# Perceiver layer on one core: query projection and streamed cross attention in one block, with the first tiles in other PSUM banks

### Which function is being tuned?

```python
x = x + xattn(layernorm(x), ctx, ...)      # 512 queries, 2 x 8192 keys (the context stands twice)
x = x + attn(layernorm(x), ...)
x = x + ffn(layernorm(x), ...)             # top 2 of 8 experts

# xattn, 16 heads of 32
q = query @ wq.T + bq
k = concat([ctx, ctx]) @ wk.T + bk
v = concat([ctx, ctx]) @ wv.T + bv
attn = softmax(q k^T / sqrt(32))
out = (attn v) @ out_proj.T + out_bias
```

### Which lines change?

`project_queries` and `attend_stream` each collect their five engine programs in a `Stage`, and `run_on` opens one block in which every engine runs the first program and then the second. The semaphores of the query projection are held until both are done. The first four tiles of chunk 0 go to other banks: three to the halves of `s[0]` and `s[1]`, which are the banks of `pq_turn`, and the last to `o`, a bank of `pq_proj`, ahead of which TensorE waits until VectorE has read three of the projected query tiles. The first scores wait for two value tiles where they waited for three, and the first outputs wait for the third.

```diff
-def project_queries(nc, ctx, opened, u, ...
+def project_queries(nc, ctx, held, opened, u, ...
-    sem = lambda n: ctx.enter_context(nc.semaphore(u + n))
+    sem = lambda n: held.enter_context(nc.semaphore(u + n))
...
+    a.q_lo_ready = lo_ready
...
-def attend_stream(nc, ctx, c_dram, ...
+def attend_stream(nc, ctx, opened, c_dram, ...
...
-    first_banks = [proj[:, :], o[:, :], s[0][:, 0:NQ], s[0][:, NQ:2 * NQ]]
+    first_banks = [s[0][:, 0:NQ], s[0][:, NQ:2 * NQ], s[1][:, 0:NQ], o[:, :]]
...
-    with nc.Block() as block:
+    with opened() as block:
...
                 if n == 0 and step == 0:
-                    pe.wait_ge(v_ready, len(FIRST) - 1)
+                    pe.wait_ge(v_ready, len(FIRST) - 2)
...
-                if g == 0:
+                if n == 0 and step == 0:
+                    pe.wait_ge(v_ready, len(FIRST) - 1)
+                elif g == 0:
                     pe.wait_ge(v_ready, KT * n + t + 1)
...
-            for output, bank in zip(FIRST, first_banks):
+            for k, (output, bank) in enumerate(zip(FIRST, first_banks)):
+                if k == len(FIRST) - 1:
+                    pe.wait_ge(a.q_lo_ready, NG - 1)
                 project(*output, bank)
...
+def run_on(nc, first, then):
+    with nc.Block() as block:
+        @block.sync
+        def _(sp):
+            first.programs["sync"](sp)
+            then.programs["sync"](sp)
...
+                first, stream = Stage(nc), Stage(nc)
                 with ExitStack() as s:
-                    project_queries(nc, s, nc.Block, "", ET, ...
+                    project_queries(nc, s, near, first, "", ET, ...
                 with ExitStack() as s:
-                    attend_stream(nc, s, ctx_t, o_acc, ...
+                    attend_stream(nc, s, stream, ctx_t, o_acc, ...
+                    run_on(nc, first, stream)
```

More of the change, by code:

```diff
@@ L171, in split_chunk_low, with project_queries @@
                             ALU.subtract).then_inc(a.c_lo_ready, parts)
-def project_queries(nc, ctx, opened, u, parts, x_dram, c_dram, w_in, b_in, b_cols, x_sb, ident, a, idle):
+def project_queries(nc, ctx, held, opened, u, parts, x_dram, c_dram, w_in, b_in, b_cols, x_sb, ident, a, idle):
     sb = lambda n, s, d=F32: ctx.enter_context(nc.sbuf_tensor(u + n, s, d))
-    sem = lambda n: ctx.enter_context(nc.semaphore(u + n))
+    sem = lambda n: held.enter_context(nc.semaphore(u + n))
     wq = sb("pq_wq", [P, ET, E])
@@ L278, in _, with attend_stream @@
                                      bias=bq[:, g:g + 1]).then_inc(hi_ready, 1)
-def attend_stream(nc, ctx, c_dram, o_acc, p_sum, a, late, late_dram, slots_dram, acc_dram, blanked):
+def attend_stream(nc, ctx, opened, c_dram, o_acc, p_sum, a, late, late_dram, slots_dram, acc_dram, blanked):
     sb = lambda n, s, d=F32: ctx.enter_context(nc.sbuf_tensor(f"as_{n}", s, d))
@@ L1382, in scalar, with _ @@
         self.programs["scalar"] = program
+def run_on(nc, first, then):
[4 more added lines that the diff above has]
+            then.programs["sync"](sp)
+        @block.gpsimd
+        def _(pool):
+            first.programs["gpsimd"](pool)
+            then.programs["gpsimd"](pool)
+        @block.vector
+        def _(dve):
+            first.programs["vector"](dve)
+            then.programs["vector"](dve)
+        @block.tensor
+        def _(pe):
+            first.programs["tensor"](pe)
+            then.programs["tensor"](pe)
+        @block.scalar
+        def _(act):
+            first.programs["scalar"](act)
+            then.programs["scalar"](act)
 def run_stages(nc, experts, stored, landed, stages, again, met):
@@ L2124, in any_path @@
                     a.c = [keep(f"c{b}", [P, ET, CH], F32, stream) for b in range(2)]
-                    project_queries(nc, s, stage(), "any_", 1, x, ctx_t, xw_in, xb_in, xb_cols, x_sb, ident, a, None)
+                    project_queries(nc, s, s, stage(), "any_", 1, x, ctx_t, xw_in, xb_in, xb_cols, x_sb, ident, a, None)
                 with ExitStack() as s:
@@ L2192, in perceiver_layer @@
                 a.c_hi, a.c_lo = ([keep(f"as_c_{n}0", [P, ET, CH], F32R, near)] for n in ("hi", "lo"))
+                first, stream = Stage(nc), Stage(nc)
                 with ExitStack() as s:
-                    project_queries(nc, s, nc.Block, "", ET, x, ctx_t, xw_in, xb_in, xb_cols, x_sb, ident, a, idle)
+                    project_queries(nc, s, near, first, "", ET, x, ctx_t, xw_in, xb_in, xb_cols, x_sb, ident, a, idle)
                 with ExitStack() as s:
-                    attend_stream(nc, s, ctx_t, o_acc, p_sum, a, [t[:] for t in late], late_dram, slots_dram, acc_dram, blanked)
+                    attend_stream(nc, s, stream, ctx_t, o_acc, p_sum, a, [t[:] for t in late], late_dram, slots_dram, acc_dram, blanked)
+                    run_on(nc, first, stream)
             with ExitStack() as s:
```

### Where does the old version spend its time?

One profiled execution on the slowest core, in us unless ns is written; L12 is line 12 of the kernel. 1 busy time (PEld: TensorE's weight loads), 2 busy tenths in 40 slices (PEclk: granted clock), 3 DMA queues, 4 the chain that ended last, 5 costly groups with the idle time before them and its releaser, 6 DMA issues. The chain is left out here.

```text
span 1270.5 us, 22842 instructions
## 1 busy us (share of the span) xinstructions
PE 1230.9 (97%) x9374; PEld 720.3 (57%) x9374; DVE 968.1 (76%) x851; ACT 826.8 (65%) x1086; POOL 146.5 (12%) x124
## 2 busy tenths in 40 slices
PE   7999999999999999999999999998897999999997
PEld 5555555555555555555555555553365777777774
DVE  6377777877777777777787777879766788888884
ACT  4676767777677777777767767667314666666662
POOL 0110101001010010100101001000002311111112
PEclk9999999999999999999999999999998899999999
DMA  5511001010010100101011010003160888777771
GB/s 188 178 35 34 14 22 34 1 34 9 26 34 2 34 4 32 34 1 34 1 34 34 1 34 1 1 2 117 36 232 6 277 281 262 251 270 250 252 247 58
DMA packets 56379, 107.91 MB, mean 85 GB/s; under 512 B 5874, under 2 KB 6002, under 8 KB 56272
## 3 DMA queue, kind: packets, MB, share of 16 engines
q1 hardware_dynamic: 53568, 101.55, 23.4%
q0 software_dynamic: 2720, 5.09, 1.7%
HBM read 95.57 MB, written 12.14 MB: 85 GB/s over the span
## 5 line engine op out<-in xcount | busy, mean ns | idle before, releaser
L527 DVE TENSOR_TENSOR p_sum<-p_sum,as_p 128x2048 f32<-128x2048 f32 x252 | 577.0, 2290 | 184.3 <-ACT as_p L494 183.5
L494 ACT ACTIVATE as_p<-as_s 128x1024 f32<-128x1024 f32 x512 | 496.2, 1022 | 122.0 <-PE as_s L423 122.0
L438 PE MATMUL as_o<-as_p,as_v 128*32 128x512 f32 x2048 | 247.1, 599 | 1.6 <-DVE o_acc L535 1.4
L375 POOL TENSOR_TENSOR as_c_lo<-as_c,as_c_hi 128x512 fp32r<-128x512 f32 x60 | 78.7, 1313 | 686.9 <-ACT as_c_hi L486 686.9
L423 PEld LDWEIGHTS as_s<-as_q_hi,as_k_hi 32*128 32x128 f32 x1024 | 49.3, 181 | 159.4 <-issue 146.8
L423 PE MATMUL as_s<-as_q_hi,as_k_hi 32*128 32x512 f32 x1024 | 129.4, 494 | 4.4 <-ACT as_p L494 3.6
L438 PEld LDWEIGHTS as_o<-as_p,as_v 128*32 128x32 f32 x2048 | 53.0, 109 | 125.0 <-issue 121.0
L423 PE MATMUL as_s<-as_q_lo,as_k_hi 32*128 32x512 f32 x1024 | 104.1, 391 | 0.0
L423 PE MATMUL as_s<-as_q_hi,as_k_lo 32*128 32x512 f32 x1024 | 103.8, 390 | 0.0
L1223 ACT ACTIVATE se_h<-se_ht,se_b_cur 128x128 f32<-128x128 f32 x128 | 36.6, 369 | 80.0 <-PE se_ht L1120 80.0
L478 ACT ACTIVATE as_k_hi<-as_proj,as_bk 128x512 fp32r<-128x512 f32 x63 | 43.5, 690 | 59.7 <-PE as_proj L404 59.7
(11 more groups left out here) (263 smaller groups left out, 1600.6 us busy)
## 6 DMA issues: line engine op xcount, KB each, us to landing
ei_wi<-w_in SPq DMA_DIRECT2D x32, 1024.0 KB, 5.3
ei_wo<-w_out SPq DMA_DIRECT2D x32, 1024.0 KB, 7.4
as_c<-ctx_t SPq DMA_DIRECT2D x16, 1024.0 KB, 5.2
slots_scratch<-as_zeros SPq DMA_DIRECT2D x10, 256.0 KB, 5.8
acc_scratch<-as_zeros SPq DMA_DIRECT2D x10, 256.0 KB, 5.6
pq_w<-xw_in SPq DMA_DIRECT2D x1, 2048.0 KB, 11.2
se_tokens<-slots_scratch SPq DMA_DIRECT2D x7, 256.0 KB, 7.4
x_sb<-x SPq DMA_DIRECT2D x4, 256.0 KB, 3.1
```

Of the source, the lines that this page charges most:

```text
L375: nc.gpsimd.tensor_tensor(c_lo[b][:, d, :], c[:, d, :], c_hi[b][:, d, :].bitcast(F32), ALU.subtract).then_inc(c_lo_ready, 1)
L438: last = nc.tensor.matmul(o[j * D:(j + 1) * D, :], v[b][:, t, feats], p[step % PR][:, j * NQ:(j + 1) * NQ], start=(t == 0), stop=(t == KT ...
L494: nc.scalar.activation(p[step % PR][:, pair * 2 * NQ:(pair + 1) * 2 * NQ], s[r][:, :], ACT.Exp, scale=SCALE).then_inc(p_ready[step % PR], 1)
L527: nc.vector.tensor_tensor(sums, sums, p[step % PR][:, :], ALU.add).then_inc(p_summed[step % PR], 1)
```

### How long did it take before?

| | |
|---|---|
| median of the runs | 1273.29 us |
| profiled execution, its own time | 1272.22 us |
| its span in the trace | 1270.5 us |
| mean granted TensorE clock | 0.991 |
| TensorE (PE) busy | 1230.9 us, 97% |
| VectorE (DVE) busy | 968.1 us, 76% |
| ScalarE (ACT) busy | 826.8 us, 65% |
| GpSimd (POOL) busy | 146.5 us, 12% |

### Did it help?

About level: a run takes 0.22% less time than it did.

The changed kernel takes 1270.64 us, the median of 20 runs (1268.51 to 1276.64), against 1274.25 us for the kernel before in 20 runs beside them. The ratio is 0.9978, with a 95% interval of 0.9967 to 0.9988: 2.8 us less, between 1.5 and 4.2 us (the two medians are 3.6 us apart). Two later comparisons gave 0.9963 (0.9946 to 0.9981) and 0.9979 (0.9963 to 0.9995), 4.7 and 2.7 us.

What follows compares the result with a forecast made beforehand. The prediction took TensorE to set the pace and summed 1.83 + 1.64 + 0.78 = 4.25 us off 1273.29 us, forecasting 1269.1 us, 8 times in 10 between 1266.8 and 1271.8 us.

Steps and rivals of the forecast that it cites:

- no change beyond 0.5%: Whole kernel: the time stays within 0.5% of the kernel before, chance 0.87; faster by more 0.10, slower by more 0.03.
- case in which the clock falls anyway: Opening: the granted clock still falls though the pause between the stages is gone, giving 1270.7 us.
- The pause between the stages: Before the first chunk matmul: TensorE's wait, released only by the jump to the next block, shrinks to nothing, 1.83 us.
- The 0.78 us of the first scores: First scores: they run under ScalarE's copy of the last value tile, now in the output bank, saving 0.78 us.
- That ScalarE had room: Before the next key tile: ScalarE idled 0.91 us, so it can take the shift from copying before it exponentiates.
- the second term of the sum: Four groups of matmuls from 27.44 to 32.80: the clock fall behind the pause goes with it, 1.64 us.
- The case that the second fall, near 50 us, goes as well: Near 50 us: the second clock fall also disappears, another 1.6 us off, giving 1267.5 us.
- a gain at the start reaches the end unreduced: First scores to 960 us: TensorE waits only 3.6 us on ScalarE, so opening gains or losses last to the end.
- The forecast way to a slower kernel: Scores and copies in new order: TensorE stops twice more for ScalarE, 1.9 us each plus 1.64 us clock falls, about 1276 us.

### Why was the prediction right, and which term was mis-sized?

The main cause of the measured outcome is that two waits of TensorE are gone, the pause of 1.83 us between the two stages and the wait of 0.78 us ahead of the first scores, in a kernel whose attention stage runs at TensorE's pace. From the start of the last query group to the third pair of scores it took 21.82 us before, with the clock fall there taken out, and 18.98 us after: 2.84 us. The measured gain is 2.8 us (ratio 0.9978, interval 1.5 to 4.2 us), and 4.7 and 2.7 us in two further comparisons; estimated at equal granted clock, it is 2.6 to 3.5 us. The prediction was 1269.1 us, with 1266.8 to 1271.8 as its range and no change beyond 0.5% as the likeliest case; the time is 1270.64 us. Its own sum was 4.25 us, of which about a third did not come. Its case in which the clock falls anyway gave 1270.7 us, almost the median; that it is so close is in part luck, since the kernel before took 1274.25 us in the 20 runs beside, 1 us more than the 1273.29 us from which the sum starts.

- **The pause between the stages, forecast at 1.83 us, was right in size and only half right in cause.** With the new banks kept and the two blocks put back, the pause of 1.83 us returned and the third pair of scores came 2.06 us later. The prediction put the pause down to the jump between blocks, though it counted on the new bank's having been read long before. With one block and the old banks TensorE still waited 1.56 us, now for VectorE to read the last projected query bank, which the first value tile was about to overwrite. So the barrier cost 0.27 us above a data dependency, and only block and banks together removed the pause.
- **The 0.78 us of the first scores was right.** With the scores waiting for the third value tile again, the third pair came 0.84 us later. That ScalarE had room, since it idled 0.91 us ahead of the second key copy, was right too: in the changed kernel that idle time is 0.05 us, and the next wait of TensorE is 1.92 us as before.
- **The step that failed is the second term of the sum: the fall of the granted clock behind the pause, booked at its full 1.64 us.** It was read from one execution. With the two blocks put back, the same 1.83 us pause had no fall behind it, nor had the 1.56 us pause with the old banks: one of three traces. One in three of 1.64 us would be 0.55 us, from too few traces to be more than a guess. Nor do the runs show a clock that the change brought back: its mean is 0.9883 to 0.9895 in four sets of the kernel before and 0.9887 to 0.9897 in three of the changed kernel. Filling the 1.56 us pause with idle matmuls moved the median from 1273.41 to 1272.79 us, within the spread of the runs. The times alone do not rule out 4.25 us, which lies inside the interval of the second comparison; the traces do, and the steady 2.84 us is enough for what was measured.
- **The case that the second fall, near 50 us, goes as well** came true in the first trace of the changed kernel by chance alone. In two further traces of the same kernel the clock fell there, and cost 1.5 us.
- **That a gain at the start reaches the end unreduced** was right up to the end of the attention stage: TensorE waited 3.6 us on ScalarE over the stage before and 3.7 us after, and the stage's last outputs come 5.93 us earlier from the start of the last query group, within 0.1 us the sum of the 2.84 us and the two clock falls of 1.64 and 1.5 us that the trace before had up to there and this one had not. The forecast way to a slower kernel, two new stops of 1.9 us, did not come.

On the clock, the Trainium skill (TensorE: Matmul & The Clock Gate, "What's actually happening") knows two levels only and calls the start of a warm stretch run-variable. The trace agrees on the levels: 0.51 in three microseconds of the kernel before is the 1.2 GHz level with a little of 2.4 GHz at its edges. What the traces show beside the second is that falls vary too: the same code fell in one trace and not in the next. A fall belongs into a sum as a chance times its price.

The experiments also found what limits the start after the change: the wait of 1.92 us ahead of the third pair of scores, which follow the second pair with no other work between. Loading the exponential table early left it at 1.92 us and the median at 1271.44 us, against 1271.02 us for the changed kernel beside it, since ScalarE then only idled until the second key tile was there. The Trainium skill (ScalarE: Activation LUTs, "What ACT_TABLE_LOAD costs") prices such a load at about 1.28 us, and a drain at about 1.38 us on top. The trace agrees on the load, 1.28 us. It shows no drain: the load starts 0.02 us after the copy ahead of it ends (38.15 to 38.17), and the exponentials start 1.29 us after its start (38.17 to 39.46). With the fourth value tile projected in that wait the kernel took 1267.96 and 1267.60 us, ratio 0.9944 (0.9922 to 0.9966) and 0.9946 (0.9926 to 0.9965) to the kernel before, and 3.1 and 3.7 us less than the changed kernel beside it (2.0 and 1.2 us at equal clock): faster than both kernels.

### What carries over to other kernels?

A pause at a stage boundary may be a buffer being emptied: ask what the next stage overwrites first, and give it what was read longest ago, before blaming the barrier. Count waits from several traces on a fixed anchor, and enter a clock fall with the share of executions that show it. A wait that the bottleneck engine keeps is best filled with work that has to be done anyway. Filling it with idle work may make it cheaper, but these runs do not show it beyond their spread. Where every run has its mean clock on record, compare at equal clock before reading medians.

### What did the runs show of the hardware?

- The clock behind one and the same pause differs between executions. Behind the 1.92 us wait it fell in six of nine traces (the kernel before, the changed kernel twice, both versions with the old banks, and the one with the early table load) and stayed at full in three (the changed kernel once, the two blocks with new banks, and the longer score wait). A fall cost 1.5 us there. With idle matmuls in the wait the one trace had no fall there, and the median was 2 us lower, with intervals that overlap.
- The clock goes with the spread of the runs: of the 20 runs of the changed kernel the fastest, 1268.51 us, had a mean granted clock of 0.992, and the slowest, 1276.64 us, had 0.984. The spread of 8.1 us is larger than any single term of this change. Over all runs the time went with the clock by 0.93 us for every 0.001.
- The pauses of 1.56 and 1.83 us had a fall behind them in one of three traces, and the one of 1.92 us in six of nine. Whether the shares differ, and why, stays open with so few traces. Open is also why taking ScalarE's parts of the next chunk one turn later lowered the time by 2.1 us at equal clock, where its trace shows a gain of 0.31 us.
